# Routing begun one batch earlier, one-hots from a 16-bit table, and all gathers behind the attention loop

**Trace summary.** The page is one execution under the profiler, slowest core; times in us unless marked ns, Lnnn a source line. Parts: engine busy times, 40 slices in busy tenths (PEclk is TensorE's granted clock), DMA queues, the critical chain, the costliest instruction groups (busy, mean ns, idle before and its releaser), DMA issues.

```text
span 421.7 us, 7006 instructions
## 1 busy us (share of the span) xinstructions
PE 304.1 (72%) x2375; PEld 242.2 (57%) x2375; DVE 307.8 (73%) x637; ACT 247.8 (59%) x394; POOL 273.7 (65%) x294
## 2 busy tenths in 40 slices
PE   1365689887686688685789969899999986981000
PEld 0243357775575467574567847688888875861000
DVE  3896947764899989999445669898989865951047
ACT  3297377963777357385244765997888875550000
POOL 6027777994669955465245687777777777887640
PEclk9996869996989768698899989999999999796555
DMA  8969410053000510000030013465456675111183
GB/s 180 157 158 235 132 35 3 0 142 91 0 6 14 168 51 8 0 6 2 6 113 8 13 35 85 114 128 127 108 140 103 139 113 106 44 52 44 44 201 100
DMA packets 29074, 33.84 MB, mean 80 GB/s; under 512 B 5936, under 2 KB 21793, under 8 KB 29040
## 3 DMA queue, kind: packets, MB, share of 16 engines
q1 hardware_dynamic: 25198, 25.50, 23.8%
q0 software_dynamic: 3840, 7.90, 10.9%
q10 hardware_dynamic: 2, 0.00, 0.0%
HBM read 17.04 MB, written 6.06 MB: 55 GB/s over the span
## 4 chain that ended last, share of the span: by engine, by line
POOL 27%; DVE 24%; PE 17%; issue 15%; DMA 8%; SPq 4%; ACT 4%; DVEq 0%; POOLq 0%; ACTq 0%
POOL xt L550 11%; POOL expert_rows L604 11%; DMA expert_rows<-yo,rt_room 5%; DVE qk L1573 3%; DVE nm L1597 3%; PE ps L700 2%; DVE ot L1667 2%; SPq L294 2%; POOL p L564 2%; PE ps L703 2%; PE ps L724 1%; PE ps L839 1%; DMA k<-ks 1%; DVE k L1570 1%; DMA hidl<-expert_rows 1%
## 5 line engine op out<-in xcount | busy, mean ns | idle before, releaser
L564 POOL TENSOR_TENSOR p<-pe,p 128x512 f16<-128x512 f32 x64 | 74.5, 1173 | 54.6 <-ACT pe L1277 28.8
L604 POOL DMA_INDIRECT expert_rows<-yo,rt_room x60 | 60.0, 1001 | 17.7 <-issue 16.3
L550 POOL DMA_INDIRECT xt<-z_rows,rt_room x60 | 59.9, 998 | 17.6 <-issue 15.5
L1277 ACT ACTIVATE pe<-ps,small 128x512 f32<-128x512 f32 x64 | 44.2, 690 | 32.7 <-PE ps L729 32.6
L1597 DVE TENSOR_REDUCE nm<-ps 128x4 f32<-128x512 f32 x64 | 42.4, 685 | 20.0 <-PE ps L703 19.6
L1277 ACT ACTIVATE p<-ps,small 128x512 f16<-128x512 f32 x64 | 44.2, 691 | 0.0
L700 PE MATMUL ps<-bs,identh 128*128 128x512 bf16 x64 | 29.2, 456 | 18.6 <-DVE nm L1597 10.2
L1875 DVE TENSOR_TENSOR hidl<-ps,hidh 128x1024 fp32r<-128x1024 f32 x30 | 36.2, 1218 | 6.5 <-ACT hidh L1349 6.5
L724 PE MATMUL ps<-idr,bt_r 128*128 128x256 f32 x128 | 37.3, 376 | 4.4 <-DMA q_even<-mvz 2.9
L1346 ACT ACTIVATE ps<-ps,bias 128x512 f32<-128x512 f32 x60 | 37.4, 662 | 1.7 <-PE ps L1020 1.7
L1349 ACT ACTIVATE hidh<-ps 128x1024 fp32r<-128x1024 f32 x30 | 30.8, 1026 | 1.0
(11 more groups left out here) (325 smaller groups left out, 880.3 us busy)
## 6 DMA issues: line engine op xcount, KB each, us to landing
wr<-in_w_cat SPq DMA_DIRECT2D x15, 512.0 KB
k<-ks SPq DMA_DIRECT2D x18, 128.0 KB, 2.7
q_even<-qz SPq DMA_DIRECT2D x6, 256.0 KB, 4.2
q_odd<-qz SPq DMA_DIRECT2D x6, 256.0 KB, 5.7
q_even<-qz SPq DMA_DIRECT2D x12, 128.0 KB, 2.4
q_odd<-qz SPq DMA_DIRECT2D x12, 128.0 KB, 2.3
back<-expert_rows SPq DMA_DIRECT2D x4, 258.0 KB, 4.4
hidl<-expert_rows SPq DMA_DIRECT2D x4, 258.0 KB, 4.7
```

The costliest lines, as they stand in the source:

```text
L550: nc.gpsimd.indirect_dma_start(xt[:, t % XRING, i, :], None, z_rows, bass.IndirectOffsetOnAxis(ap=from_row[:, m:m + 1], axis=0)).then_inc( ...
L564: nc.gpsimd.tensor_tensor(p2[:, n % 2, c], pe[:, n % 2, c], p1[:, n % 2, c], ALU.subtract).then_inc(s["p2_done"], 1)
L604: nc.gpsimd.indirect_dma_start(expert_rows, bass.IndirectOffsetOnAxis(ap=to_row[:, t * TB + i:t * TB + i + 1], axis=0), yo[:, t % YRING, i ...
L1277: A(buf[:, n % 2, g * 512:(g + 1) * 512].rearrange("p (i a c) -> p i a c", a=2, c=BQ), src, ACT.Exp, bias=small[:, 1:2]).then_inc(s[done], 1)
```

**Old kernel.**

| what | value |
|---|---|
| time, median of 3 executions | 425.98 us (424.84 to 427.56) |
| the profiled execution | 423.4 us |
| its span in the profile | 421.7 us |
| VectorE / TensorE / GpSimd / ScalarE busy | 307.8 / 304.1 / 273.7 / 247.8 us |
| gathers (L550) and scatters (L604) in the chain that ended last | 11% and 11% of the span |
| four `base` additions (L611), one of them in that chain | 1.18 us |
| batch 3, 203 to 246 us: TensorE and GpSimd busy | 40.3 and 20.5 of 43 us |

**Task.**

```python
xn = _layernorm(x, axis=-1)
x = x + _L0_attn_ref(xn, ...) + _L0_ffn_ref(xn, ...)
# _L0_attn_ref: 16 heads, window of 65 keys with relative bias, plus linear attention,
#   mixed by a gate; output projection
# _L0_ffn_ref:
xn = (x - mu) * jax.lax.rsqrt(var + EPS) * ln_g + ln_b
abel = jax.nn.gelu(xn @ abel_w + abel_b, approximate=False)
logits = xn @ gate_w_moe + gate_b_moe
tw, ti = jax.lax.top_k(logits, K)                  # K = 2 of E = 8
tw = jax.nn.softmax(tw, axis=-1)
h = jax.nn.gelu(jnp.einsum('bsd,edf->besf', xn, w1) + b1[None, :, None, :], approximate=False)
eo = jnp.einsum('besf,efd->besd', h, w2) + b2[None, :, None, :]
moe = jnp.einsum('besd,bse->bsd', eo, wdense)      # wdense holds tw at the picked experts
nonabel = moe @ rot                                # rot: product of three matrix exponentials
g = jax.nn.sigmoid(jnp.concatenate([abel, nonabel], -1) @ mix_w + mix_b)
return residual + abel * (1.0 - g) + nonabel * g
```

**Patch.** The routing's steps start at head pair 0 of batch 0 and end at pair 3 of batch 1. The one-hots of offsets become 32 single instructions that read a 16-bit table of 129 columns, with operands written as three parts, in place of 4 instructions that read a 32-bit table; the block one-hots read their own table in three parts. The offset is held negated (the table runs downwards), which leaves three instructions of index arithmetic in place of four. The inversion moves to pairs 3 and 4 of batch 2, the row numbers to pair 5. No gather is issued within the loop; the four `base` additions are issued behind the last scatter.

```diff
-        ROWS_AHEAD = 4 * XRING
-        ROWS_BESIDE = 7
+        ROWS_EARLY = 6
+        ROWS_AHEAD = TB * XRING
+        ROWS_BESIDE = 1
...
             for n in range(NPAIR * NB):
+                if n == 0:
+                    pick_order()
                 if n == 1:
-                    order_tables()
-                if n == NPAIR + 4:
+                    rank_tables()
+                if n == 6:
+                    tile_tables()
+                if n == NPAIR + 1:
                     inverse_tables()
...
-                if u in (10, 12, 14, 15):
-                    base((10, 12, 14, 15).index(u))
-
+            for b in range(NB):
+                base(b)
...
-                            if b == 1:
+                            if b == 0:
+                                logits()
                                 te.wait_ge(s["logit_made"], 1)
+                            else:
+                                te.wait_ge(s["rank_taken"], 1)
                             queries(b + 2, 7)
...
                     if b == 0 and p == 7:
                         te.wait_ge(s["v32_done"], 6)
-                        logits()
-                    if b == 1 and p == 3:
-                        te.wait_ge(s["qk32_done"], 2 * NB)
-                        te.wait_ge(s["negmaxT_done"], 4)
+                        te.wait_ge(s["negmaxT_done"], 3)
                         ranks()
-                    if b == 2 and p >= 6:
-                        if p == 6:
-                            te.wait_ge(s["negmaxT_done"], 7)
-                        for c in range((p - 6) * 2, (p - 6) * 2 + 2):
+                    if b == 2 and p == 3:
+                        te.wait_ge(s["negmaxT_done"], 6)
+                        for c in range(ONE_HOTS - 1):
                             slots_inverted(c)
+                    if b == 2 and p == 4:
+                        slots_inverted(ONE_HOTS - 1)
...
-                link(V.tensor_scalar(blk, slot, 1.0 / P, 0.5 / P - 0.5, ALU.mult, ALU.add))
-                link(V.tensor_scalar(blk, blk, 12582912.0, None, ALU.add))
-                link(V.tensor_scalar(blk, blk, -12582912.0, None, ALU.add))
-                V.scalar_tensor_tensor(slot, blk, -float(P), slot, ALU.mult, ALU.add).then_inc(s["order_made"], 1)
+                link(V.tensor_scalar(blk, slot, 0.5 - P / 2, TO_BLOCK, ALU.add, ALU.add))
+                link(V.tensor_scalar(blk, blk, -TO_BLOCK, None, ALU.add))
+                V.tensor_tensor(slot, blk, slot, ALU.subtract).then_inc(s["order_made"], 1)
...
-                V.tensor_tensor(offs[:, js, :], iota_r.rearrange("p (j c) -> p j c", j=1).broadcast_to((P, 8, P)),
-                                off.broadcast_to((P, 8, P)), ALU.is_equal)
                 for j in range(8 * c, 8 * c + 8):
-                    last = V.tensor_scalar(blks[:, j, :], iota_r[:, 0:NSLOT_BLK], blk[:, j:j + 1], r1[:, 5, j % NT:j % NT + 1], ALU.is_equal, ALU.mult)
+                    V.tensor_scalar(offs[:, j, :], iota_r.rearrange("p (a c) -> p a c", a=3), off[:, j:j + 1], None, ALU.is_equal)
+                    last = V.tensor_scalar(blks[:, j, :], iota_b.rearrange("p (a c) -> p a c", a=3), blk[:, j:j + 1],
+                                           r1[:, 5, j % NT:j % NT + 1], ALU.is_equal, ALU.mult)
...
-                    if b == 1:
+                    if b == 0 and 1 <= p <= 3 or b == 1 and p <= 3:
                         next(route, None)
-                    if b == 2 and p % 2 == 0 and p // 2 < ONE_HOTS:
-                        one_hots(p // 2)
-                    if b == NB - 1 and p == 0:
-                        rows_of_slots()
+                    if b == 2 and p < ONE_HOTS:
+                        one_hots(p)
```

More of the change, by code:

```diff
@@ L25, in attention_and_moe_block @@
     NSLOT_BLK = NTILE * TB
+    OFF = P + 1
+    TO_BLOCK = 1.5 * 2.0 ** 30
     XRING = 8
@@ L94, in attention_and_moe_block @@
         earlier = rt_room[:, left + P:left + 3 * P // 2].bitcast(bf16)
-        iota_r = rt_room[:, left:left + P]
+        iota_r = rt_room[:, left:left + P // 2 + 1].bitcast(f16)[:, 0:OFF]
+        iota_b = rt_room[:, left + P // 2 + 4:left + P // 2 + 4 + NSLOT_BLK]
         count_r = rt_room[:, left + P:left + 2 * P].bitcast(i32)
-        sid = rt_room[:, P:P + NPICK * NSLOT_BLK]
         tok1 = rt_room[:, 2 * P:2 * P + NSLOT_BLK]
@@ L103, in attention_and_moe_block @@
         to_row = rt_room[:, 4 * P + 64:4 * P + 64 + NSLOT_BLK].bitcast(i32)
-        dump_i = rt_room[:, left + P + 64:left + 2 * P].bitcast(i32)
-        dump = rt_room[:, 5 * P:5 * P + NSLOT_BLK]
+        dump = rt_room[:, left + P:left + P + NSLOT_BLK]
         row1 = rt_room[0:1, 0:3 * P + E]
@@ L161, in attention_and_moe_block @@
         vres = [vres_01[:, 0, :], vres_01[:, 1, :], win_t[:, S:3 * S], lin_t[:, 2 * S:4 * S]]
-        offs = k_1[:, :, :].bitcast(f16).rearrange("p n c -> p (n c)")[:, 0:NPICK * NT * P].rearrange("p (j c) -> p j c", c=P)
+        offs = k_1[:, :, :].bitcast(f16).rearrange("p n c -> p (n c)")[:, 0:NPICK * NT * OFF].rearrange("p (j c) -> p j c", c=OFF)
         blks = qk32_0[:, :, :].bitcast(f16).rearrange("p a c -> p (a c)")[:, 0:NPICK * NT * NSLOT_BLK].rearrange("p (j c) -> p j c", c=NSLOT_BLK)
@@ L511, in _, with pick_order, rank_tables @@
             nc.gpsimd.tensor_scalar(st[:, :, 15], st[:, :, 14], -2.0, None, ALU.mult).then_inc(s["residual_cols"], 1)
-            def order_tables():
+            def pick_order():
                 pool.wait_ge(s["bias_low"], 1)
+                link(nc.gpsimd.iota(order_i, pattern=[[0, NT], [1, E]], base=-100, channel_multiplier=0))
+                nc.gpsimd.tensor_copy(rt[:, 0, :, :].rearrange("p t e -> p (t e)"), order_i).then_inc(s["order_made"], 1)
+            def rank_tables():
                 link(nc.gpsimd.memset(order_f, 1.0))
@@ L519, in order_tables, with tile_tables @@
                 link(nc.gpsimd.tensor_copy(earlier, order_f))
-                link(nc.gpsimd.memset(onesh, 1.0))
+                nc.gpsimd.memset(onesh, 1.0).then_inc(s["order_made"], 1)
+            def tile_tables():
                 link(nc.gpsimd.memset(upto, 1.0))
@@ L526, in order_tables @@
                 link(nc.gpsimd.iota(count_up, pattern=[[1, NTILE], [0, E]], base=0, channel_multiplier=0))
-                link(nc.gpsimd.iota(order_i, pattern=[[0, NT], [1, E]], base=-100, channel_multiplier=0))
-                link(nc.gpsimd.tensor_copy(rt[:, 0, :, :].rearrange("p t e -> p (t e)"), order_i))
                 nc.gpsimd.tensor_copy(late[:, 96:96 + NTILE * E], count_up).then_inc(s["order_made"], 1)
@@ L533, in inverse_tables @@
                 pool.wait_ge(s["rank_taken"], 1)
-                link(nc.gpsimd.iota(count_r, pattern=[[1, P]], base=0, channel_multiplier=0))
-                link(nc.gpsimd.tensor_copy(iota_r, count_r))
                 link(nc.gpsimd.iota(count_r[:, 0:NT], pattern=[[P, NT]], base=1, channel_multiplier=1))
-                link(nc.gpsimd.iota(dump_i, pattern=[[0, 8], [P, 2 * TB]], base=NPICK * TOK + 1, channel_multiplier=1))
-                nc.gpsimd.tensor_copy(r1[:, 5, :], count_r[:, 0:NT]).then_inc(s["order_made"], 1)
+                link(nc.gpsimd.tensor_copy(r1[:, 5, :], count_r[:, 0:NT]))
+                link(nc.gpsimd.iota(count_r, pattern=[[-1, P]], base=0, channel_multiplier=0))
+                link(nc.gpsimd.tensor_copy(iota_r[:, 0:P], count_r))
+                link(nc.gpsimd.memset(iota_r[:, P:OFF], 1.0))
+                link(nc.gpsimd.iota(count_r[:, 0:NSLOT_BLK], pattern=[[P, NSLOT_BLK]], base=0, channel_multiplier=0))
+                link(nc.gpsimd.tensor_copy(iota_b, count_r[:, 0:NSLOT_BLK]))
+                link(nc.gpsimd.iota(count_r[:, 64:128], pattern=[[0, 8], [P, 2 * TB]], base=NPICK * TOK + 1, channel_multiplier=1))
+                nc.gpsimd.tensor_copy(dump, count_r[:, 64:64 + NSLOT_BLK]).then_inc(s["order_made"], 1)
             def slot_block_in(m):
@@ L544, in slot_block_in @@
                     pool.wait_ge(s["rows_known"], 1)
-                    pool.wait_ge(s["st_ps"], 2 * NPAIR * (NB - 1))
                     for b in range(NB):
                         pool.wait_ge(z_out[b], 16)
+                    for j in range(2):
+                        pool.wait_ge(q_in[NB - 1][j], 16 * NTERM)
+                    pool.wait_ge(k_in[NB - 1], 16 * NTERM)
+                if t == ROWS_EARLY and i == 0:
+                    pool.wait_ge(s["st_ps"], 2 * NPAIR * (NB - 1))
                 if t >= XRING and i == 0:
@@ L797, in ranks @@
                 te.wait_ge(s["onehot_made"], 1)
-                te.wait_ge(s["order_made"], 1)
+                te.wait_ge(s["order_made"], 2)
                 m = onehot.rearrange("p t e -> p (t e)")
@@ L812, in slots_inverted @@
                     k, t = divmod(j, NT)
-                    last = mm(ps[:, 7, k * NSLOT_BLK:(k + 1) * NSLOT_BLK], offs[:, j, :], blks[:, j, :], start=(t == 0), stop=(t == NT - 1))
```

(43 more changed lines are left out.)

**Forecast.** The prediction took VectorE to bound loop batches 1 and 2, and GpSimd's gapless queue the stretch behind the loop. Its terms, -9 + 7.6 - 4.8, gave about -6 us: 420 us, range 410 to 431.

**After the run.** The edit cost 2.0% of the run time.

The changed kernel takes 433.99 us (432.1 to 434.7) against 425.41 us of the kernel before in the same comparison: ratio 1.0198, 95% interval 1.013 to 1.0267, so slower by 8.6 us. The profiled execution took 433.92 us, its span is 432.0 us.

What follows compares the result with a forecast made beforehand.

Steps and rivals of the forecast that it cites:

- Six gathers join the queue: Behind the loop: six gathers leave the loop's last batch for GpSimd's queue, adding 6 x 1.26 = 7.6 us.
- The base additions leave the queue: Behind the loop: four base additions move to when the last rows land, giving 4 x 1.2 = 4.8 us back.
- The loop ends about 9 us earlier: Attention loop: 8 us less in batch 2 and 5 us less in batch 1, against 4 us more in batch 0.
- the two terms of the queue: GpSimd's queue behind the loop: 7.6 us more for six gathers, 4.8 us less for four base additions.
- Batch 0 was to grow by 4 us: Loop's batch 0, VectorE 17 us idle: takes the first three routing steps from batch 1, 4 us more.
- Batch 1 was to shrink by 5 us: Loop's batch 1: loses some 11 us of VectorE routing work, 5 us less since other engines come next.
- Batch 2 was to shrink by 8 us: Loop's batch 2: 64 one-hot instructions at about 0.2 us give 12 us in place of 19.5; 8 us less.
- The strongest way to the other side: Loop's one-hots: all 64 still held up at 0.52 us, 33 us for 19.5, about 436 us; slower by over 1%: 0.23.

**Why the prediction was wrong.**

The change was forecast at 420 us, 6 us faster, and takes 434.0 us, 8.6 us slower than the 425.4 us of the kernel before.

**Main cause of the measured outcome: the six gathers that left the attention loop.** Behind the loop GpSimd issues gathers and scatters without a gap until the last scatter, and the kernel's end follows that scatter by some 24 us. In the loop's last batch the gathers ran in idle time of GpSimd: the batch takes the same time with them and without (46.9 us in the kernel before, 43.8 us in the changed one). Behind it each is one more entry of 1.30 us. The kernel before with this part alone takes 432.7 us against 423.6, and the change with only the gathers put back into the loop takes 424.1 us against 424.7, no slower than the kernel before.

- *"Six gathers join the queue, 6 x 1.26 = 7.6 us."* Right in kind, and small: alone they cost 9.2 us. In the traces the queue grew from 151.7 to 160.4 us, 8.7 us: six steps of 1.30 us are 7.8, and a step that is 0.008 us longer over 123 steps is the other 0.9. What made the step longer is open.
- *"The base additions leave the queue, 4.8 us back."* Right in kind and 1 us too large: alone they bring 3.9 us (419.7 against 423.6). They fit into the time in which the last rows land, with 2.9 us to spare.
- *"The loop ends about 9 us earlier."* This is the step that failed, and with it the sum: in the medians the routing's place costs about 4 us in place of the 9 that were to be gained, some 13 us, while the two terms of the queue were off by 1.6 and 0.9 us. In the trace after the change the loop's last pair begins 6.4 us later. All three terms were off:
  - Batch 0 was to grow by 4 us and grew by 8.5. I had read VectorE's idle 17 us there as room. The chain of the batch passes through TensorE, VectorE, GpSimd and the DMA queue in turn to make the queries two batches ahead, and the routing was put in front of it on two of them. With the logits alone early the batch took 46.5 us, with the steps early as well 49.6 (47.8 with the gathers put back), with neither 40.0. Of the logits' 6.5 us some 3.9 are the logits and the wait for their result, and some 3.2 are the scores and products behind them, which ran at a granted clock of 0.52 in place of 1.00 (6.4 in place of 3.2 us for 41 matmuls). The forecast had no term for the clock. Before, the logits' 3.6 us lay where TensorE waited 1.55 us more for a DMA.
  - Batch 1 was to shrink by 5 us and shrank by 1.2, though VectorE had 9 us less work there (the three steps moved add up to 10 us before, not 11). That it was busy for 46 of 50 us did not make it what the batch waits for; the chain after the change goes through GpSimd's splits and the DMA issues.
  - Batch 2 was to shrink by 8 us and grew by 1.1. The one-hots keep VectorE busy for 17.7 us in place of 19.2, not for 12: six of the 64 met a difference on GpSimd, took up to 1.2 us in place of 0.24 to 0.30, and added some 5 us. Cutting 4 wide instructions into 32 narrow ones saved nothing of itself: a pair is issued each 0.39 us, eight pairs in 3.1 us, where one wide one (1.2 us) and eight narrow ones (0.22 us each) took 3.0. So only an escape from the hold-ups could have paid, and these went from eight to six. The row numbers, 2.5 us of VectorE, came into this batch as well, and the forecast had not counted them there.
- In the medians the earlier routing costs about 4 us: 424.1 against 419.8 us with and without it, the gathers being in the loop in both. Some of what batch 0 loses is given back in the later batches; which wait gives it back was not isolated.
- *The strongest way to the other side, one-hots held up at 0.52 us each, 33 us and 436 us in all.* Near the time by luck: six were held up and all 64 took 17.7 us, no more than before, and a kernel that keeps them and has the gathers and the routing put back takes 419.8 us, 1% under the kernel before.

The parts close the sum: gathers +9.2, base additions -3.9, routing's place +4.3, one-hots and earlier row numbers about 0: +9.6 us against 8.6 measured. Without the routing's place they give 424.7 + 9.2 - 3.9 = 430.0 us, and the change with the routing put back took 429.8. The prediction had the two terms of the queue, +2.8 net, and lost on a gain of the loop that was not there.

My first explanation after the result also fell. From the trace alone, in which the loop ends 6.4 us late and the queue is only 3.4 us longer, I had taken batch 0 for the main cause and expected 426 to 428 us with the routing put back; it took 429.8 us. The 3.4 us were the net of a large loss and a gain that hid it.

**What to carry to other kernels.**

Where an engine issues without a gap up to the end, count its entries there and look for idle time of the same engine earlier: an entry moved out of such idle time costs its full step, and one moved past the last needed entry gives it back. An engine's busy share of a stretch does not say that the stretch waits for it, and its idle share does not say that there is room; follow the chain that opens the next stage, and see on which engines the moved work stands in front of it. A difference between two traces is a net: put parts back one at a time, and do one part alone, before naming a cause.

**What the runs showed of the hardware.**

In the queues of six kernels, of 114 to 124 entries each, GpSimd issued gathers and scatters of 128 rows, in two of them with four additions between, at a mean step of 1.296 to 1.318 us. Gathers and scatters differ little (1.301 and 1.305 us in the mean after the change); single steps of either went up to 1.8 us.

TensorE's granted clock fell to its half level (1.2 of 2.4 GHz) in or behind the logits in the three kernels that have them at the start of batch 0: 0.50 from 66.6 to 72.3 us after the change, 0.52 from 66.6 to 73.0 us with the logits alone early, 0.68 from 66.0 to 72.0 us with the gathers put back. In the five other kernels it was 1.00 from 66.0 to 72.0 us. The same 41 matmuls took 6.4 us at 0.52 and 3.2 us at 1.00.

A VectorE instruction of 128x129 16-bit values with one tensor operand and a column of scalars took 0.24 us alone and 1.16 us when it began 0.08 us after a difference on GpSimd; it ended with that difference. The Trainium skill, page "SBUF — State Buffer", section "Who interferes with whom", states that VectorE and GpSimd share a pair of SBUF ports as an exclusive lock, which VectorE instructions want in a two-port mode or with two SBUF inputs. The waiting of 1.16 us to the end of the difference agrees with such a lock. Which of the two conditions holds for this instruction, with its odd rows in three parts, no run here shows; the form that was hoped to escape was held up all the same.
